# Three layer norms transposed as fp16 halves by DMA instead of by TensorE, in a fused transformer layer with routed experts

**Trace summary.** One profiled execution on the slowest core, in us unless ns is written; L12 is line 12 of the kernel. 1 busy time (PEld: TensorE's weight loads), 2 busy tenths in 40 slices (PEclk: granted clock), 3 DMA queues, 4 the chain that ended last, 5 costly groups with the idle time before them and its releaser, 6 DMA issues.

```text
span 823.6 us, 20494 instructions
## 1 busy us (share of the span) xinstructions
PE 788.4 (96%) x7831; PEld 519.6 (63%) x7831; DVE 539.9 (66%) x1161; ACT 396.0 (48%) x647; POOL 142.6 (17%) x380
## 2 busy tenths in 40 slices
PE   5899999999999999999889999999999999999995
PEld 3456666666665666565437767667777766677763
DVE  2265666665566656656776777757788777777880
ACT  2343333333333333334426666656666766766670
POOL 2211123333222223311220000001101010011110
PEclk9999999999999999999999999999999999999999
DMA  9999665566555655555259999949999999999930
GB/s 349 386 352 378 251 252 212 203 235 247 217 211 193 242 218 191 228 216 235 72 193 337 375 384 384 366 169 365 349 379 374 369 389 360 389 350 366 388 131 13
DMA packets 46661, 232.99 MB, mean 283 GB/s; under 512 B 9030, under 2 KB 9158, under 8 KB 22035
## 3 DMA queue, kind: packets, MB, share of 16 engines
q1 hardware_dynamic: 42770, 223.36, 72.0%
q0 software_dynamic: 3840, 8.93, 2.8%
HBM read 219.12 MB, written 16.84 MB: 286 GB/s over the span
## 4 chain that ended last, share of the span: by engine, by line
PE 76%; POOL 7%; DVE 6%; issue 5%; ACT 2%; DMA 2%; POOLq 1%; DVEq 0%; SPq 0%; ACTq 0%
PE out_fc_ps L710 13%; PE scores_ps L539 7%; PE out_fc_ps L509 5%; PE out_fc_ps L511 5%; PE out_fc_ps L510 5%; PE q_routing_ps L509 4%; PE q_routing_ps L511 4%; PE q_routing_ps L510 4%; PE k_self_scores_ps L511 4%; PE k_self_scores_ps L510 4%; PE k_self_scores_ps L509 4%; PE u_att_ps L622 3%; PE out_fc_ps L607 2%; PE transposes_a_ps L518 2%; PE u_att_ps L509 2%
## 5 line engine op out<-in xcount | busy, mean ns | idle before, releaser
L880 DVE SCALAR_TENSOR_TENSOR ions_then_split_chunks<-raw_weights,ions_then_split_chunks 128x2048 f16<-128x2048 f32 x64 | 145.4, 2285 | 57.7 <-ACT ions_then_split_chunks L837 57.3
L837 ACT ACTIVATE ions_then_split_chunks<-raw_weights 128x2048 f16<-128x2048 f32 x64 | 120.3, 1934 | 0.0
L509 PE MATMUL q_routing_ps<-ctions_then_expert_tiles,ions_then_split_chunks 128*128 128x128 f16 x512 | 87.8, 220 | 0.0
L510 PE MATMUL q_routing_ps<-ctions_then_expert_tiles,ions_then_split_chunks 128*128 128x128 f16 x512 | 87.7, 219 | 0.0
L511 PE MATMUL q_routing_ps<-ctions_then_expert_tiles,ions_then_split_chunks 128*128 128x128 f16 x512 | 87.7, 219 | 0.0
L880 DVE SCALAR_TENSOR_TENSOR text_then_split_chunks<-ntext_then_raw_weights,text_then_split_chunks 128x2048 f16<-128x2048 f32 x32 | 72.8, 2288 | 7.1 <-ACT text_then_split_chunks L837 7.1
L1191 POOL DMA_INDIRECT out<-ctions_then_expert_tiles x16 | 27.9, 1746 | 280.4 <-DVE ctions_then_expert_tiles L1123 165.6
L856 ACT ACTIVATE ctions_then_expert_tiles<-q_routing_ps,ctions_then_expert_tiles 128x128 f32<-128x128 f32 x128 | 37.4, 398 | 76.2 <-PE q_routing_ps L511 76.2
L856 ACT ACTIVATE ctions_then_expert_tiles<-k_self_scores_ps,ctions_then_expert_tiles 128x128 f32<-128x128 f32 x128 | 36.9, 382 | 56.2 <-PE k_self_scores_ps L511 56.2
L837 ACT ACTIVATE text_then_split_chunks<-ntext_then_raw_weights 128x2048 f16<-128x2048 f32 x32 | 61.3, 1935 | 0.0
L710 PE MATMUL out_fc_ps<-ntext_then_raw_weights,ctions_then_expert_tiles 128*128 128x512 f32 x128 | 56.3, 592 | 0.0
(11 more groups left out here) (208 smaller groups left out, 2174.3 us busy)
## 6 DMA issues: line engine op xcount, KB each, us to landing
raw_weights<-w SPq DMA_DIRECT2D x64, 1024.0 KB, 7.1
ntext_then_raw_weights<-w SPq DMA_DIRECT2D x48, 1024.0 KB, 7.0
ntext_then_raw_weights<-ctx_tr SPq DMA_DIRECT2D x16, 1024.0 KB, 6.7
ntext_then_raw_weights<-ctx SPq DMA_DIRECT2D x16, 1024.0 KB, 6.8
text_then_split_chunks<-ctx_tr SPq DMA_DIRECT2D x16, 1024.0 KB, 6.7
text_then_split_chunks<-ctx SPq DMA_DIRECT2D x16, 1024.0 KB, 6.8
text_then_split_chunks<-w SPq DMA_DIRECT2D x16, 1024.0 KB, 10.0
slot_table<-rows_for_slots SPq DMA_DIRECT2D x16, 258.0 KB, 10.8
```

Of the source, the lines that this page charges most:

```text
L509: pe.matmul(out_ps, left[0], right[0], start=first, stop=False)
L510: pe.matmul(out_ps, left[0], right[1], start=False, stop=False)
L837: act.activation(w_split[kk][:, 0], raw[kk], ACT.Copy, scale=WS).then_inc(w_hi[kk], 1)
L880: dve.scalar_tensor_tensor(out=dst, in0=src, scalar=scale, in1=high, op0=ALU.mult, op1=ALU.subtract).then_inc(done, 1)
```

**Timings so far.**

| what | before |
|---|---|
| median of 3 runs | 825.16 us (823.88 to 825.38) |
| the profiled execution: its time, its span | 825.31 us, 823.6 us |
| TensorE (PE) busy in the span | 788.4 us (96%) |
| VectorE (DVE), ScalarE (ACT), GpSimd (POOL) busy | 539.9 us (66%), 396.0 us (48%), 142.6 us (17%) |
| chain that ended last, share of PE | 76% |
| 60 to 360 us (steady steps): PE busy in 40 us from 180 us, granted clock, DMA share | 39.78 us, 1.00, 0.56 |
| start of the first scores matmul of two steps in a row | 182.33 us, 205.69 us |
| 372 to 420 us (end of the first stage): PE busy of 48 us | 41.38 us |
| transposes into `transposes_b_ps` | 192 matmuls (16 tiles x 3 norms x 4), 8.8 to 416.3 us |

**Task.**

```python
def xattn(p, ctx, W, b):
    s = p @ (ctx @ W.T + b).T            # (64 x 512) scores for each sequence
    return relu((softmax(s) @ ctx) @ W.T + b)

def attn(h):                             # causal, inside each sequence
    q, k = rope(bf16(h @ Wq.T)), rope(bf16(h @ Wk.T))
    o = where(causal, exp(q @ k.T / sqrt(512)), 0).sum(-1)
    return relu(o * fc1_w + fc1_b) @ fc2_w.T + fc2_b

def ffn(h):                              # 16 experts, 128 slots each
    score = softmax(h @ Wg + bg); idx, gate = argmax(score), max(score)
    pos = running_count_of(idx)          # tokens with pos >= 128 are dropped
    y[e] = relu(buf[e] @ W1[e] + b1[e]) @ W2[e] + b2[e]   # hidden 2048
    return y[idx, pos] * gate

x = x + xattn(layernorm(x), ctx, ...)
x = x + attn(layernorm(x), ...)
x = x + ffn(layernorm(x), ...)
```

**Modification.** The normalised rows are no longer transposed by TensorE. ScalarE writes the high fp16 half and VectorE the low half of the rows as they lie (a new buffer `parts`, 128 x 2 x 512 fp16, one for all three norms), and ScalarE issues one DMA transpose of both halves (256 KB) from `parts` into the transposed operand tile. Since `parts` is one buffer, each high half waits until the DMA transpose before it has landed (`x2_in`, `x3_in`, `p_in`). TensorE waits for that landing where it waited for the low half. The k projection is now in one piece, the router's logits come after the second quarter of the output projection, and the prefix count comes in the next step, ahead of the second half of the scores (for the last tiles at the end of their step). On VectorE the low half and rotation of k and the low half of the first norm come ahead of the router's small operations. The `keep_clock` matmuls of the first steps read `W_U` instead of `p_transposed`, the first run of them is 5 instead of 10 matmuls and waits for the first projection's high half. The bank `transposes_b_ps` and three of its semaphores are gone (their declarations are left out here).

```diff
--- before.py
+++ after.py
@@ -46,7 +46,7 @@
-RESTS_FIRST = (10, 18, 16)
+RESTS_FIRST = (5, 18, 16)
...
@@ -106,6 +106,7 @@
         x_res = sb("x_to_add", [P, D], F32)
         hat = sb("normalised", [P, D], F32)
+        parts = sb("high_and_low", [P, 2, D], F16)
         p_t = sb("p_transposed", [P, 2, C, P], F16)
...
@@ -523,11 +523,14 @@
             A = slice(None)
-            def keep_clock(n):
+            def keep_clock(n, tile=None):
                 for _ in range(n):
-                    pe.matmul(scores_ps[:, :], p_t[:, 0, 0], flat_high(p_t), start=True, stop=True)
+                    if tile is None:
+                        pe.matmul(scores_ps[:, :], p_t[:, 0, 0], flat_high(p_t), start=True, stop=True)
+                    else:
+                        pe.matmul(scores_ps[:, :], tile[:, 0, 0, 0:P], tile[:, 0, 0], start=True, stop=True)
...
@@ -546,6 +549,13 @@
                         mm = three(ps[:, cols(oc)], both(w, c, cols(oc)), both(x2_t, c, A), c == 0, c == C - 1)
                 return mm
+
+            def prefix(t):
+
+                pe.wait_ge(onehot_done, t + 1)
+                pe.wait_ge(carry_done, t + 1)
+                pe.matmul(q_ps[:, PX:PX + E], before, onehot[:], start=True, stop=False)
+                pe.matmul(q_ps[:, PX:PX + E], ones16, carry[:], start=False, stop=True).then_inc(px_done, 1)
...
@@ -567,10 +577,12 @@
                     mm.then_inc(st_done, 1)
                     rest(0)
+                if not straight or 3 <= i <= TILES:
+                    prefix(i - 3)
                 if cur:
                     score_chunks(p, (2, 3)).then_inc(s_done, 1)
                 if ahead:
-                    pe.wait_ge(p_lo, i + 2)
+                    pe.wait_ge(p_in, 16 * (i + 2))
                     after(pe, att_scaled, i)
...
@@ -587,7 +599,7 @@
                     mm.then_inc(pb_done, 1)
                     if straight and i == -1:
-                        keep_clock(RESTS_FIRST[1])
+                        keep_clock(RESTS_FIRST[1], W_U)
                 if back2:
...
@@ -606,11 +618,6 @@
                     pe.matmul(of_ps[:, :], inner[:], fc2[:], start=True, stop=True).then_inc(fc2_done, 1)
                     rest(2)
-                if back1:
-                    pe.wait_ge(ln_hat[1], i)
-                    if not ahead:
-                        pe.wait_ge(x3_lo, i - 2)
-                    transpose4(tr_b, hat).then_inc(x2_tr, 1)
                 if cur:
...
@@ -623,9 +630,9 @@
                     mm.then_inc(att_done, 1)
                     if straight and i == 0:
-                        keep_clock(RESTS_FIRST[2])
+                        keep_clock(RESTS_FIRST[2], W_U)
                 if back1:
-                    pe.wait_ge(x2_lo, i)
+                    pe.wait_ge(x2_in, 16 * i)
                     after(pe, pos_done, i - 2)
...
@@ -637,20 +644,9 @@
                     if straight and i == 1:
                         pe.wait_ge(proj_lo, 4)
-                    project(k_ps, W_K, (0, 1))
-                if back2:
-                    pe.wait_ge(ln_hat[2], i - 1)
-                    transpose4(tr_b, hat).then_inc(x3_tr, 1)
+                    project(k_ps, W_K, range(C)).then_inc(k_done, 1)
+                if back2:
                     rest(3)
-                if back1:
-                    project(k_ps, W_K, (2, 3)).then_inc(k_done, 1)
-                if back2:
-                    pe.wait_ge(x3_lo, i - 1)
-                    pe.wait_ge(q_cast, min(i, TILES) if straight else i)
-                    for c in range(C):
-                        mm = three(q_ps[:, RT:RT + E], both(x3_t, c, A), both(wg_split, c, A), c == 0, c == C - 1)
-                    mm.then_inc(logits_mm, 1)
-                    rest(4)
                 if cur:
...
@@ -659,25 +655,24 @@
                     if cur:
                         mm = three(of_ps[:, :], both(att_t, c, A), both(W_O, c, A), c == 0, c == C - 1)
-                    if ahead2 and c == 0:
-
-                        pe.wait_ge(ln_hat[0], i + 3)
-                        transpose4(tr_b, hat).then_inc(p_tr, 1)
-                    if back2 and c == C - 2:
-
-                        pe.wait_ge(onehot_done, i - 1)
-                        pe.wait_ge(carry_done, i - 1)
-                        pe.matmul(q_ps[:, PX:PX + E], before, onehot[:], start=True, stop=False)
-                        pe.matmul(q_ps[:, PX:PX + E], ones16, carry[:], start=False, stop=True).then_inc(px_done, 1)
-                        rest(5)
+                    if back2 and c == 1:
+                        pe.wait_ge(x3_in, 16 * (i - 1))
+                        pe.wait_ge(q_cast, min(i, TILES) if straight else i)
+                        for d in range(C):
+                            route = three(q_ps[:, RT:RT + E], both(x3_t, d, A), both(wg_split, d, A),
+                                          d == 0, d == C - 1)
+                        route.then_inc(logits_mm, 1)
+                        rest(4)
                 if cur:
                     mm.then_inc(out_done, 1)
+                if straight and i >= TILES:
+                    prefix(i - 2)
+                    rest(5)
             pe.wait_ge(consts_in, 16)
-            pe.wait_ge(ln_hat[0], 1)
-            transpose4(tr_b, hat).then_inc(p_tr, 1)
-            pe.wait_ge(p_hi, 1)
-            keep_clock(RESTS_FIRST[0])
+            pe.wait_ge(p_in, 16)
+            pe.wait_ge(proj_hi, 1)
+            keep_clock(RESTS_FIRST[0], W_U)
             each_step(pe, step)
...
@@ -749,6 +744,12 @@
                                scale=moments[:, 1:2]).then_inc(ln_hat[n], 1)
+            def transpose(dst, source, produced, count, landed):
+
+                alone(act, produced, count)
+                act.dma_start_transpose(dst[:, :, :, :].rearrange("p s c n -> p (s c) n"),
+                                        source[:, :, :].rearrange("p s d -> p (s d)")).then_inc(landed, 16)
+
             def step(i, k, p, ahead2, ahead, cur, back1, back2):
...
@@ -776,7 +777,12 @@
                     proj_high(3)
                 if back1:
-                    hi(flat(x2_t, 0), tr_b[:, :], x2_tr, i, x2_hi)
+                    act.wait_ge(p_in, 16 * min(i + 2, TILES) if straight else 16 * (i + 2))
+                    if straight and i >= TILES - 1:
+                        act.wait_ge(x3_in, 16 * (i - 2))
+                    hi(parts[:, 0], hat[:], ln_hat[1], i, x2_hi)
+                    alone(act, k_done, i - 1)
+                    transpose(x2_t, parts, x2_lo, i, x2_in)
                 if cur:
...
@@ -785,29 +791,40 @@
                     act.activation(att[:], ua_ps[:, :], ACT.Copy, scale=rden).then_inc(att_scaled, 1)
                 if back2:
-                    act.wait_ge(x2_tr, min(i, TILES) if straight else i)
+                    act.wait_ge(x2_lo, min(i, TILES) if straight else i)
                     if not (straight and i == TILES + 1):
                         normalise(2, i - 2, row[:, p, 0:D], row[:, p, D:D + 2])
+                    act.wait_ge(x2_in, 16 * (min(i, TILES) if straight else i))
+                    hi(parts[:, 0], hat[:], ln_hat[2], i - 1, x3_hi)
                 if back1:
...
                     hi(flat(att_t, 0), tr_a[:, :], att_tr, i + 1, att_hi)
                 if back2:
-                    hi(flat(x3_t, 0), tr_b[:, :], x3_tr, i - 1, x3_hi)
+                    alone(act, logits_mm, i - 2)
+                    transpose(x3_t, parts, x3_lo, i - 1, x3_in)
                 if ahead2:
                     if not back1:
-                        act.wait_ge(p_tr, i + 2)
+                        act.wait_ge(p_lo, i + 2)
                     elif not back2:
-                        act.wait_ge(x2_tr, i)
+                        act.wait_ge(x2_lo, i)
                     else:
-                        act.wait_ge(x3_tr, i - 1)
+                        act.wait_ge(x3_lo, i - 1)
                     normalise(0, i + 2, x_ahead[:], mv[:, 0])
...
                     hi(qk[:, 1, :], k_ps[:, :], k_done, i, k_cast, scale=1.0 / WS)
                 if ahead2:
-                    hi(flat(p_t, 0), tr_b[:, :], p_tr, i + 3, p_hi)
+                    if back2:
+                        act.wait_ge(x3_in, 16 * (i - 1))
+                    elif back1:
+                        act.wait_ge(x2_in, 16 * i)
+                    else:
+                        act.wait_ge(p_in, 16 * (i + 2))
+                    hi(parts[:, 0], hat[:], ln_hat[0], i + 3, p_hi)
+                    alone(act, pb_done, i + 2)
+                    transpose(p_t, parts, p_lo, i + 3, p_in)
                 if back2:
...
@@ -826,7 +843,8 @@
             normalise(0, 0, x_ahead[:], mv[:, 0])
-            hi(flat(p_t, 0), tr_b[:, :], p_tr, 1, p_hi)
+            hi(parts[:, 0], hat[:], ln_hat[0], 1, p_hi)
+            transpose(p_t, parts, p_lo, 1, p_in)
             proj_high(0)
...
@@ -932,7 +950,7 @@
                 if starting:
```

(43 more changed lines are left out.)

**Predicted.** The prediction took TensorE's order of matmuls to bound the first stage's steps. Its sum was 825 - 25 (transposes gone) + 13 (second-norm waits) + 3 (last steps) = 816 us, 8 times in 10 between 799 and 858 us.

**Outcome.** Run time went up by 9.6%.

The changed kernel takes 905.32 us (median of 4 runs), 1.0961 times the time before (95% interval 1.0919 to 1.1003). The kernel is some 79 us slower, where 816 us had been forecast, 8 times in 10 between 799 and 858 us.

The account below looks back on a forecast made before the run.

Parts of the forecast that it names:

- Step 1: First-stage steps: TensorE's own order of matmuls is the bound, busy 39.78 of 40 us; a step takes 23.4 us.
- Step 2: Second norm: transposing DMA lands in 3 to 3.5 us, so the q projection waits about 0.8 us in 16 steps, 13 us.
- The 3 us allowed for the last steps: Last steps of the first stage: TensorE has no other work to hide a landing, some 3 us in all.
- Step 3: Third norm (k projection, half the output projection behind it) and first norm (next step's scores): over 3 us slack, little waiting.
- Step 4: TensorE in the first stage: removing 48 groups of four transposes, 0.53 us each, gives back about 25 us.
- Step 5: Slower case: DMA transpose takes 4.5 us; second and third norm wait 1.2 us more in 16 steps, 38 us, giving 854 us.

**Why the prediction was wrong.**

**The main cause.** The failed step is that a DMA transpose was taken to land in 3 to 3.5 us for all 16 tiles. It does so in a quiet stretch, but at both ends of the stage, where bulk loads are in flight, transposes landed late, and TensorE, which works in order, stood and waited (from 112 to 127 us it was not busy at all). In the first steps four of them took 8.3 to 23.0 us, next to the 1 MB loads of ctx and the projections and the fill of the slot table; in the last steps three took 6.3 to 8.4 us, next to the expert weights. With TensorE's transposes kept in the first steps alone the changed kernel took 857.15 us instead of 903.46 us; kept in the last steps too it took 830.21 us. So 46 of the 79 us come from the first steps, 27 from the last, and 5.5 from the ten steps between.

**Why they land late.** Three parts can be told apart, from the packet records.

The first is a wait before the first packet. It was 3.7 to 4.4 us in three of the four late transposes of the first steps and in the three of the last steps, against 1.2 us in a quiet stretch. Plain copies of the same 256 KB and transposes of half the size waited as long (3.5 to 4.2 us), so it is not a matter of the transpose. Why it is about 4 us stays open. In the last steps this is the greater part: there the transposes landed in 6.3 to 8.4 us and the copies in 5.8 to 7.6 us, and the stretch from the last load of `x_to_add` to the end was 472.7 and 473.2 us. Fewer packets gave nothing back of the last 27 us; only TensorE's transposes did.

The second is the number of packets, and it counts in the first steps. The DMA view of the changed kernel for 104 to 129 us (per queue: packets, MB, share; then issues with the time to landing):

```profile
q1 hardware_dynamic: 477, 3.31, 67.4%
q10 hardware_dynamic: 1056, 0.26, 36.0%
ntext_then_raw_weights<-ctx SPq DMA_DIRECT2D x2, 1024.0 KB, 23.4
x_transposed<-high_and_low ACTq DMA_TRANSPOSE x1, 23.0
```

256 KB by the transposing queue are 1056 packets, 3.31 MB by the load queue 477. Where both queues share the 16 DMA engines, a small packet (0.018 us) can have to wait for one of the load queue (0.309 us for 8 KB), and a transpose has 64 to bring through each engine. The Trainium skill says of such turns ("DMA: Bandwidth & Descriptors", section "Queues, rings and completion order") that each engine goes round the queues that have work, packet by packet. With the loads of ctx cut into 2 KB packets the trace agrees: 1167 packets of other queues started during one transpose's 1056. With plain copies of the same bytes, which are 128 packets of 2 KB, the first steps' landings were 6.6 to 8.0 us and 30 of the 52 us of delay there went away. With half of each transpose they were 5.7 to 12.3 us, and the delay was 27 us. With ctx loaded in packets of 2 KB none was above 12.2 us, but one grew from 8.3 to 12.2 us and the kernel took 917.96 us, so that run by itself supports no more than the count of packets.

The third is seen in the 23 us case alone, and it stays open. From 112 to 117 us the transpose's own packets lasted 0.32 us each (median) and not 0.018 us, though only 18 load packets started beside 267 of them. Then 12 load packets of 8 KB lasted 8.4 to 9.4 us each, between 117 and 127 us. So most of these 18.9 us are not turns. With plain copies no packet lasted over 2.1 us, with half transposes none over 3.2 us. The records name no engine, and no run isolates what held them.

**Step 1, what bounds the kernel.** That TensorE's order of matmuls bounds the steady steps was right for the kernel before and no longer true after. The 0.53 us per group of transposes were taken out, but the step went from 23.4 to 23.85 us and not down.

**Step 2, the landing of a transpose, taken as 3 to 3.5 us from plain loads of that size.** Right in a quiet stretch: median 3.1 us. The q projection waited 0.89 to 1.64 us for it in seven steady steps, where 0.8 us had been forecast. The failing step is to take this one figure for all 16 tiles. The page before shows DMA busy at 0.9 and more for the first 80 us, and its 1 MB loads and 258 KB fills land in about 7 and 10.8 us; the operands' route was put onto just that resource. The 3 us allowed for the last steps were 27 us, and nothing was allowed for the first, which cost 46 us.

**Step 3, the third and first norm "should wait little".** The logits waited 0.72 us for the third norm's transpose in a steady step, so this was too low, but it did not decide:

**Step 4, 25 us back from TensorE.** It never came back in the steady steps, and not because of the landings or of ScalarE's issue of the DMA (1.25 us for a transpose, 0.47 us for a copy). With copies (median landing 2.3 us) the middle steps were 23.9 us long, with half transposes (2.4 to 2.7 us) 23.8 us, with full ones (3.1 us) 23.85 us; with the new order and TensorE's transposes they were 22.9 us. The chain of waits of the changed kernel for 230 to 262 us holds no landing at all. It goes round by the norms' small operations on GpSimd, ScalarE and VectorE:

```profile
232.90 0.27 POOL minus_mean_over_std L1168
233.92 0.58 ACT qk L733
235.48 0.60 DVE high_and_low L896
236.08 0.60 DVE qk_rotated L1066
237.77 0.61 DVE x L963
240.69 0.66 DVE small L987
244.10 0.56 DVE normalised L1004
244.74 0.64 ACT high_and_low L733
246.01 0.69 DVE rows_for_slots L1020
248.76 0.34 POOL newton L365
```

The third residual's addition (`rows_for_slots`) now stands behind the high half (ScalarE) and the low half (VectorE) of the second norm: it starts 2.26 us after the start of the matmul that feeds it (246.01 - 243.75), against 1.17 us before (191.48 - 190.31). Before, these are:

```profile
190.31 1.12 PE L607 MATMUL out_fc_ps<-fc,inner 128*128 128x512 f32 x2
191.48 0.69 DVE L1000 TENSOR_TENSOR rows_for_slots<-out_fc_ps,x 128x512 f32<-128x512 f32 x1 [0.89 <-PE out_fc_ps L607]
```

and after:

```profile
243.75 1.12 PE L619 MATMUL out_fc_ps<-fc,inner 128*128 128x512 f32 x2
246.01 0.68 DVE L1020 TENSOR_TENSOR rows_for_slots<-out_fc_ps,x 128x512 f32<-128x512 f32 x1
```

From this addition hang the third norm's statistics, its rows, and the operations of the next step. That this delay makes the whole difference to 22.9 us is read from the chain, not isolated by a run.

**Step 5, the other side.** The strongest case against was put at 854 us, by a landing of 4.5 us in every step. Its direction was right and its mechanism wrong: the steady landings were 3.1 us, and the loss sat in the transposes that met bulk loads. Slower had been given a chance of 0.42, less than faster, and the range ended at 858 us, below the measured 905 us.

**What was no cause.** The other order of the logits, the prefix count and VectorE's operations, put alone into the kernel before, gave 822.48 us, 0.3% faster. The lower granted clock (0.79 and 0.74 between 60 and 140 us) followed the idle time of TensorE; with TensorE's transposes in the first steps it was 1.00 there.

**What to carry to other kernels.**

Before an operand's route moves from a compute engine to DMA, cost it stretch by stretch: a landing measured in a quiet stretch holds only there. Where bulk loads were in flight, even a plain copy of 256 KB took 5.8 to 8.0 us instead of 2.3 us, and a transfer in many small packets took longer still in the first steps. So keep such a transfer off the path in stretches that fill and drain a pipeline; fewer packets help only with a part. And matmul time taken from a busy TensorE comes back only if no loop of small dependent operations on the other engines is nearly as long as the step: here the step was 22.9 us with the transposes on TensorE and 23.85 us without them.

**What the runs showed of the hardware.**

- A DMA transpose of 128 x 1024 fp16 inside SBUF is slower than a copy of the same bytes: 1.41 us from first to last packet in a quiet stretch, against 0.83 us, and 3.1 us from issue to landing, against 2.3 us. The Trainium skill ("Advanced Engine Details and Errata", section "X-Bar Transpose (TRN2)") calls the two as fast as each other; here the measurement differs, and it decides.
- Its issue holds ScalarE's queue for 1.25 us, that of the plain copy for 0.47 us.
- A load and a transpose in flight together can move far less than the loads alone: 146 GB/s over 104 to 129 us, and 30 to 60 GB/s in parts of it, where the kernel before moved 336 GB/s from 60 to 100 us.
- With bulk loads in flight, a 256 KB move inside SBUF can wait about 4 us for its first packet, whether it is a transpose (3.7 to 4.4 us) or a copy (3.7 to 4.2 us), against 1.1 to 1.2 us in a quiet stretch.
